# The next expert's weights rounded by ScalarE inside the chunks, PoolE left with the subtraction

## The diff under test

ScalarE takes the rounding of the pieces of the second to the eighth expert; it does it in the steps 1, 4 and 6 of the first and of the second chunk of the expert before, one piece in each, and waits there for the piece's load. PoolE keeps the subtraction of every piece, and the rounding of the first expert's.

```diff
-            def split(e, n, par, again):
-
-                if again and n == 0:
-                    pool.wait_ge(y_done, YT * (e - 1))
-                wait_alone(pool, stage_in[n % NSTAGE], 16 * (NPIECE // NSTAGE * e + n // NSTAGE + 1), pool_passed)
+            def split(e, n, par):
+
                 src = stage[n % NSTAGE][:, :]
                 hi, lo = piece_dst(wh[par], n), piece_dst(wl[par], n)
-                pool.tensor_copy(hi, src).then_inc(w_hi, 1)
+                if e == 0:
+                    wait_alone(pool, stage_in[n % NSTAGE], 16 * (n // NSTAGE + 1), pool_passed)
+                    pool.tensor_copy(hi, src).then_inc(w_hi, 1)
                 pool.wait_ge(w_hi, NPIECE * e + n + 1)
                 pool.tensor_tensor(lo, src, hi.bitcast(F32), ALU.subtract).then_inc(w_ready, 1)
...
+                    def high_weights(n):
+
+                        if e + 1 == E:
+                            return
+                        if n == 0 and e:
+                            act.wait_ge(y_done, YT * e)
+                        act.wait_ge(stage_in[n % NSTAGE], 16 * (NPIECE // NSTAGE * (e + 1) + n // NSTAGE + 1))
+                        act.activation(piece_dst(wh[1 - par], n), stage[n % NSTAGE][:, :], ACT.Copy)\
+                           .then_inc(w_hi, 1)
+
...
                                 high_hidden(c, f - 1, n)
                             if c == 1 and f == EARLY:
                                 high_rows(e + 1, 0)
+                            if c == 0 and f in (1, 4, 6):
+                                high_weights({1: 0, 4: 1, 6: 2}[f])
+                            if c == 1 and f in (1, 4, 6):
+                                high_weights({1: 3, 4: 4, 6: 5}[f])
                         high_hidden(c, KF - 1, n)
```

More of the change, by code:

```diff
@@ L600, in _ @@
             for n in range(NPIECE):
-                split(0, n, 0, False)
+                split(0, n, 0)
                 if n + 1 == NSTAGE:
@@ L622, in _ @@
             for n in range(NPIECE):
-                split(1, n, 1, False)
+                split(1, n, 1)
             for it in range(1, E // 2):
@@ L626, in _ @@
                     for n in range(NPIECE):
-                        split(2 * it + par, n, par, True)
+                        split(2 * it + par, n, par)
             def gather(b, k, dst, arrived):
```

## The computation

```python
logits = clip(xf @ Wr); top_v, top_i = top_k(logits, 2)            # 4096 tokens, 8 experts, capacity 1280 each
xe = zeros((E, cap + 1, D)).at[experts, pos_safe].set(xf[tokens])[:, :cap]
h  = silu(einsum('ecd,edf->ecf', xe, W1)) * einsum('ecd,edf->ecf', xe, W3)   # D 256, F 1024
ye = einsum('ecf,efd->ecd', h, W2)
out = zeros((T, D)).at[tokens].add(wk[:, None] * yp)               # yp: each token's rows of ye
```

## Where the time went without the edit

| | us |
|---|---|
| median of 3 runs (820.98 to 825.4) | 825.24 |
| profiled execution, its own time | 828.35 |
| its span | 826.5 |
| TensorE busy | 701.4 (85%) |
| VectorE busy | 390.2 (47%) |
| PoolE busy | 319.6 (39%) |
| ScalarE busy | 277.6 (34%) |
| PoolE `w_hi` casts, 48 pieces | 56.8, mean 1.18 |
| PoolE `w_lo` subtractions, 48 pieces | 116.9, mean 2.44 |

### One profiled run, no edit

One profiled execution on the slowest core, in us unless ns is written; L12 is line 12 of the kernel. 1 busy time (PEld: TensorE's weight loads), 2 busy tenths in 40 slices (PEclk: granted clock), 3 DMA queues, 4 the chain that ended last, 5 costly groups with the idle time before them and its releaser, 6 DMA issues. The chain is left out here.

```text
span 826.5 us, 12249 instructions
## 1 busy us (share of the span) xinstructions
PE 701.4 (85%) x4518; PEld 640.3 (77%) x4518; DVE 390.2 (47%) x859; ACT 277.6 (34%) x632; POOL 319.6 (39%) x252
## 2 busy tenths in 40 slices
PE   2797997629998899979989999899799989989900
PEld 1356886627998788979988999898789988889900
DVE  7859675613444442274263342534542353234652
ACT  3634662312332242234333332333233333234300
POOL 4515177766406300180081004504600081067784
PEclk9998996678999999999999999999999999999965
DMA  7960023327303130022231302231203021134355
GB/s 262 418 265 1 8 103 108 113 86 243 139 13 98 40 114 27 28 82 69 102 92 53 115 13 72 77 129 42 82 22 128 13 90 52 36 103 116 109 186 165
DMA packets 46706, 82.98 MB, mean 100 GB/s; under 512 B 5411, under 2 KB 33193, under 8 KB 45964
## 3 DMA queue, kind: packets, MB, share of 16 engines
q1 hardware_dynamic: 31372, 56.46, 19.6%
q0 software_dynamic: 6144, 16.62, 6.6%
q10 hardware_dynamic: 9088, 8.65, 3.1%
HBM read 50.16 MB, written 31.72 MB: 99 GB/s over the span
## 5 line engine op out<-in xcount | busy, mean ns | idle before, releaser
L1406 DVE TENSOR_TENSOR hm<-sg,ps 128x256 f32<-128x256 f32 (+3 forms) x184 | 97.6, 531 | 317.3 <-ACT sg L804 313.7
L584 POOL CAST w_hi<-stage 128x1024 fp32r<-128x1024 f32 x48 | 56.8, 1183 | 355.2 <-PE ps L1015 339.4
L1013 PE MATMUL ps<-xl_later,w_hi 128*128 128x512 f32 (+3 forms) x480 | 169.0, 352 | 0.1
L1015 PE MATMUL ps<-xh_later,w_lo 128*128 128x512 f32 (+3 forms) x480 | 168.3, 351 | 0.0
L1014 PE MATMUL ps<-xh_later,w_hi 128*128 128x512 f32 (+3 forms) x480 | 168.1, 350 | 0.0
L1013 PE MATMUL ps<-w_lo,act_h 128*128 128x256 f32 x528 | 153.7, 291 | 13.5 <-DVE act_l L1396 12.9
L804 ACT ACTIVATE sg<-ps 128x256 f32<-128x256 f32 (+3 forms) x184 | 86.6, 471 | 231.9 <-PE ps L1015 226.7
L1014 PE MATMUL ps<-w_hi,act_h 128*128 128x256 f32 x528 | 150.5, 285 | 0.0
L1015 PE MATMUL ps<-w_hi,act_l 128*128 128x256 f32 x528 | 150.3, 285 | 0.0
L1396 DVE TENSOR_TENSOR act_l<-hm,act_h 128x256 fp32r<-128x256 f32 (+3 forms) x184 | 144.0, 785 | 12.2 <-ACT act_h L788 8.6
L586 POOL TENSOR_TENSOR w_lo<-stage,w_hi 128x1024 fp32r<-128x1024 f32 x48 | 116.9, 2435 | 3.8
(11 more groups left out here) (200 smaller groups left out, 852.3 us busy)
## 6 DMA issues: line engine op xcount, KB each, us to landing
stage<-in_L_ffn_W_dram SPq DMA_DIRECT2D x48, 512.0 KB, 4.8
expert_slots<-zeros SPq DMA_DIRECT2D x1, 10240.0 KB, 41.0
rows<-expert_slots SPq DMA_DIRECT2D x16, 512.0 KB, 4.0
expert_slots<-ys ACTq DMA_DIRECT2D x26, 256.0 KB, 2.3
xs<-in_x_dram SPq DMA_DIRECT2D x4, 1024.0 KB, 11.1
out_dram<-xs SPq DMA_DIRECT2D x11, 256.0 KB, 3.5
rows<-expert_slots SPq DMA_DIRECT2D x9, 256.0 KB, 2.8
expert_slots<-ys ACTq DMA_DIRECT2D x14, 128.0 KB, 1.9
```

The source lines that it names most:

```text
L584: pool.tensor_copy(hi, src).then_inc(w_hi, 1)
L1013: pe.matmul(o, ah, bl, start=first, stop=False)
L1015: return pe.matmul(o, al, bh, start=False, stop=last)
L1406: dve.tensor_tensor(hm[f % 2][:, 0:n], sg[f % 2][:, 0:n], p_u[f % 2][:, 0:n], ALU.mult)\
```

## Forecast, written ahead of the run

TensorE was taken to bound the experts, idling 26.4 us for hm and act_l mainly in first chunks. From 825 us, plus 15 for the first expert's delay, minus 6 gained, came 834 us; 8 in 10 between 823 and 843.

## Measured

The edit cost 2.0% of the run time.

The median is 839.27 us (837.91 to 847.69, 4 runs) against 825.32 us (820.98 to 826.49, 4 runs) for the kernel before: 14 us more. The means stand at 1.020 to each other, with a 95% interval of 1.0124 to 1.0276 (the medians alone at 1.017): slower. The profiled execution took 839.04 us, its span is 837.2 us.

A forecast was written before the change was run, and what follows sets the result against it.

The forecast's parts named there:

- this stall: First expert: ScalarE waits in step 1 for the second expert's first piece; the second chunk's transposes start 15 us later.
- The step that was too small: First expert, after 193: the rest of the first chunk, with its first tile's W2 product, takes some 9 us.
- The gain of the later experts: First chunks: less TensorE idle time from casts leaving PoolE and spread subtractions; about 1 us an expert, 6 us in all.
- VectorE stands still during PoolE's instructions: Experts' first chunks: act_l of 256 columns lasts 2.10 us, ending only after PoolE's 2.47 us subtraction; 384 columns take 0.55 us.
- the spread of the subtractions over two chunks: Each expert: three of six subtractions move into the second chunk, whose longer steps hide them; 0.5 us idle at its end.
- the idle time that stays: First chunks: the last two subtractions fall just ahead of the W2 product, which needs act_l; about 3 us idle left.
- The other side: Experts: spread subtractions hide wholly, all 26 us of idle go, 814 us; faster by over 0.5% was given 0.11.

## Afterwards

### Why the prediction was right, and where it missed

**The main cause.** The change is slower because ScalarE works in order, and its first rounding, in step 1 of the first expert's first chunk, waits for the second expert's first piece. That load stands behind all the tokens' transfers and lands at 191.1 us, while ScalarE comes to the rounding at 159: ScalarE waits 32.2 us, and TensorE, whose next steps need the silus behind it, 31.9. Before, TensorE did that whole chunk first and then waited 17.0 us for the second chunk's rows; now the rows wait for the chunk. With the second expert's roundings alone given back to PoolE the kernel took 821.27 us instead of 839.27; with them alone on ScalarE it took 848.12, against 826.44 for the kernel before. The Trainium skill (TensorE: Matmul & The Clock Gate, the table at its head) describes ScalarE's queue as strictly first in, first out; the trace agrees, as silus whose inputs were ready by 161 us ran only at 192.09 and 192.66.

**The sum.** The prediction added 15 us for this stall to 825 and took off 6 us that the later experts were to gain: 834 us, slower. Measured are 839.27 us, slower, inside its range of 823 to 843. By the profiles the stall is 17.3 us (from the first expert's first copy, `xh`, to the copy ahead of its second chunk 55.5 us instead of 38.2) and the gain 6.9 us (from there to the last copy of the last expert 590.4 us instead of 597.3). By the medians they are 18.0 us (839.27 - 821.27) and 5.2 us (826.44 - 821.27). What was mis-sized is the stall.

**The step that was too small.** The prediction let the rest of the first chunk (four steps and the product with W2 of its first tile) take "some 9 us" after 193. It took 205.38 - 192.97 = 12.4 us. TensorE came back from its 31.9 us of waiting at its lower clock: two matmuls in a row are 0.21 us apart at 193.35 and 0.12 us apart ahead of the wait and again from 198.7 on. The first 25 matmuls took 5.6 us, some 2.6 more than at 0.12. From 192 to 207 the granted clock is 0.78 (full is 1; the lower of the two levels, 1.2 GHz, is half of 2.4) where it was 0.98 before. These are the stretches, after and then before: us, busy PE, PEld, DVE, ACT and POOL with instructions, granted clock, DMA share, GB/s.

```profile
192.00:207.00 15.00, 12.94 (x87) 12.77 (x88) 9.26 (x13) 7.26 (x19) 7.41 (x3) 0.78 0.38 119
```

```profile
192.00:207.00 15.00, 15.00 (x75) 12.69 (x74) 6.27 (x7) 4.89 (x10) 14.67 (x9) 0.98 0.59 187
```

And PoolE's first three subtractions, which before ran under the second chunk, now met this chunk: TensorE waited another 1.10 us for an `act_l` (VectorE's subtraction) that the third had held up.

**The gain of the later experts.** Its size was right, 6 us forecast and 5 to 7 measured, but in part by luck: the prediction took all of it from idle time of TensorE, and in the profiled executions most of it is not idle time. TensorE's waits for VectorE did shrink, from 26.4 us to 21.7. Its whole idle time from the copy ahead of the first expert's second chunk to the last copy fell only from 30.7 us to 29.5, as waits for which the profile shows no cause grew. The other 5.6 us are busy time: the same number of recorded matmuls ran faster, at a granted clock of 0.99 instead of 0.98. These are the stretches, after and then before, and below them one in the second expert in which TensorE was never idle, after and then before:

```profile
206.45:796.89 590.44, 560.99 (x3796) 526.33 (x3794) 246.20 (x425) 236.08 (x501) 140.80 (x83) 0.99 0.23 74
189.92:787.25 597.33, 566.62 (x3796) 533.28 (x3795) 254.39 (x425) 200.01 (x462) 198.19 (x130) 0.98 0.24 78
```

```profile
289.23:316.28 27.05, 27.05 (x143) 23.13 (x142) 12.55 (x19) 13.84 (x25) 7.19 (x3) 1.00 0.18 54
275.78:303.83 28.05, 28.05 (x143) 24.16 (x143) 11.63 (x19) 10.98 (x22) 0.03 (x1) 0.96 0.13 39
```

About 1 us of the 5.6 was only moved: before, the first expert's second chunk followed the 17.0 us wait and ran at 0.95 (28.4 us busy), after at 1.00 (27.3). With the second expert's roundings given back to PoolE, busy time was 4.9 us and idle time 3.2 us below before. These are single executions, and the one of before lies 1.9 us above the median of its kernel; what raised the clock no run separates.

The prediction's reading that VectorE stands still during PoolE's instructions held for its subtractions: an `act_l` of 256 columns takes 0.42 us alone and 2.31 us when it meets a subtraction. Said of VectorE as a whole it was too wide, as its product `hm`, with one operand in PSUM, took 0.42 us beside the same subtraction. The Trainium skill (SBUF — State Buffer, the section on SBUF's two separate sides) says that the port pair shared by VectorE and GpSimd is locked for a whole instruction by whichever starts first, an operation of GpSimd or one of VectorE with two SBUF inputs; the trace agrees, the `hm` included.

Two more details of that gain were wrong. The prediction counted the spread of the subtractions over two chunks as part of it; with the same spread and the casts (the roundings) kept on PoolE the kernel took 825.11 us, no measurable change (ratio 0.9977 to 1.0036). So what is shown to count is that the casts of 1.2 us left PoolE, on top of the spread. And the idle time that stays was expected ahead of the W2 product, for `act_l`. It lies mostly inside the steps: 16.9 of the 21.7 us are waits for `hm` (13.5 before), as a held-up `act_l` delays the `hm` behind it in VectorE's queue, and only 4.8 are for `act_l` (12.9 before).

**The other side did not come.** The prediction's strongest way to a faster kernel was that all 26 us of waits for VectorE would go. 21.7 us of them stayed, as three subtractions of 2.4 us still fall into each first chunk with its steps of 1.4 us.

### What to carry to other kernels

Before work is moved to an engine that works in order, find in the trace when its input is there in each iteration, the first above all; an early iteration may run long before the loads that the steady state always finds done. An engine off the path can wait at no cost (PoolE waited 9.6 us for that piece and held nobody up), but it does not hand that freedom on with the work. Gate the moved work by iteration: here the same change without its first iteration is 0.6% faster than before, instead of 2.0% slower.

### What was not expected of the hardware

ScalarE's rounding of 128x1024 from fp32 to fp32r takes 1.05 us, about what PoolE's cast took where it was shortest (1.03 us; 1.18 on the mean). So the gain of the later experts does not come from a faster rounding, but from one beside which VectorE goes on: in the second expert's first chunk ScalarE rounded from 273.96 to 275.01, and the `act_l` that began at 274.13 took its 0.42 us.
